# Expert tiles by token half: 39 tiles each, a 24-buffer ring, and the sum of the first half moved in among the tiles of the second

### Which function is being tuned?

```python
for t in range(4):                                   # attention rounds
    xc = x_ctx * mask[:, :, None]
    joint = concat([x, xc, (x @ w_pl.T + b_pl) * (xc @ w_pc.T + b_pc)])
    q, k, v = ...                                    # from joint; k and v scaled per sequence
    score = where(adj == r, q @ w1[r] + k @ w2[r])   # one of four edge types per pair
    prob = softmax(where(adj > 0, leaky(score), -9e15))
    x_ctx = concat([xc, prob @ v]) @ w_mu.T + b_mu
h = concat([x, x_ctx]) @ w_cb.T + b_cb
# experts: 4096 tokens, E = 8, F = 512, top 2
probs = softmax(h @ gate_w.T);  topk_probs, topk_idx = top_k(probs, 2)
hidden = relu(einsum('th,ehf->tef', h, w1) + b1)
all_out = einsum('tef,efh->teh', hidden, w2) + b2
out = x + sum(all_out[topk_idx] * topk_probs)
```

### What does the change do?

The row regions, the counts and the list of tiles are made for each token half by itself; each half has a fixed number of tiles, 64 / 2 + 7 = 39, so there are 78. All tile loops are written out. The rings of tile inputs and of results have 24 buffers instead of 16. GpSimd stores tiles 0 to 9, then sends the 32 scatters of the second half in one run, then stores the rest. The gate and list steps of the second half sit behind the bias additions of tiles 0 to 22 on VectorE. The first half's results are read back before the load of tile 63 and summed on VectorE behind tiles 45 to 77; the second half is summed at the end. In the last two rounds of the second group GpSimd makes its two small copies for a quarter (`step_weights`) one quarter ahead, before the split of the present quarter's scores, and sends one scatter in each of the first eight quarters and two in each of the next twelve.

```diff
@@ constants
-MT = -(-(KTOP * TOK // 128 + E - 1) // 8) * 8
 ALPHA = 0.2
 BIG = 9000000000000000.0
 HT = NT // 2
-SPAN = TOK // 128 + 1
+SPAN = HT + 1
+REGION = E * SPAN + 1
+LT = KTOP * HT + E - 1
+WORDS = -(-LT // 8)
+MT = 2 * LT
 ROW = D + 1
-RING = 16
-EARLY = 24
+RING, HR = 24, 16
+FIRST_SENT = (GROUPS * STEPS - 2) * UNITS
 NONE = 2 * KTOP * TOK
 AC = 2 * TYPES
...
@@ buffers
-        yb = [spare[:, j * D:(j + 1) * D] for j in range(RING)]
-        w1t = [spare[:, RING * D + j * F:RING * D + (j + 1) * F] for j in range(2)]
-        hT = [spare[:, RING * D + (2 + j) * F:RING * D + (3 + j) * F] for j in range(2)]
+        w1t = [spare[:, HR * D + j * F:HR * D + (j + 1) * F] for j in range(2)]
+        hT = [spare[:, HR * D + (2 + j) * F:HR * D + (3 + j) * F] for j in range(2)]
-        xg = [spare2[:, j * ROW:(j + 1) * ROW] for j in range(RING)]
+        spare3 = vac_all[:, :, :, :].rearrange("p u b d -> p (u b d)")
+        spare4 = xs_all[:, :, :].rearrange("p u d -> p (u d)")
+        yb = [(spare if j < HR else spare4)[:, j % HR * D:(j % HR + 1) * D] for j in range(RING)]
+        xg = [(spare2 if j < HR else spare3)[:, j % HR * ROW:(j % HR + 1) * ROW] for j in range(RING)]
+        payf = pay[:, :, :, :].rearrange("p k t d -> p (k t d)")
+        HQ = HT // SG
+        yin = [(payf if q < HQ else w1f)[:, q % HQ * YW:(q % HQ + 1) * YW].rearrange(
+        xe_s = nc.dram_tensor("expert_inputs", [2 * REGION, 128, ROW], fp32, kind="Internal").ap()
...
@@ tile ring, list words
+        def ring(i):
+            return i % RING
+        def lap(i):
+            return i // RING
+            def __init__(self, eng):
+                self.eng, self.words = eng, {}
+            def __call__(self, i):
+                h, s = i // LT, i % LT
+                word = h * WORDS + s // 8
+                if word not in self.words:
+                    if s == 0:
+                        self.eng.wait_ge(s_te, h + 1)
+                    self.words.pop(word - 2, None)
+                    self.words[word] = self.eng.value_load(te[0:1, word:word + 1], min_val=0, max_val=E ** 8 - 1)
+                return (self.words[word] >> (3 * (s % 8))) & (E - 1)
...
@@ sync engine
+            def load(i):
+                h, s = i // LT, i % LT
+                if s == 0:
+                    sp.wait_ge(s_te, h + 1)
+                    sp.wait_ge(s_fill, 16 * (2 + (h + 1) * E))
+                    for j in range(UNITS):
+                        sp.wait_ge(s_disp[j], 64 * (h + 1))
+                if i >= RING:
+                    sp.wait_ge(s_sy[ring(i)], 16 * lap(i))
+                q = sp.value_load(tq[0:1, h, s:s + 1], min_val=0, max_val=2 * REGION - 1)
+                sp.dma_start(xg[ring(i)], xe_s[bass.ds(q, 1), :, :].rearrange("q p d -> (q p) d")).then_inc(s_g[ring(i)], 16)
+            def results(h):
+                for j in range(RING):
+                    sp.wait_ge(s_sy[j], 16 * len(range(j, (h + 1) * LT, RING)))
+                for q in range(h * HQ, (h + 1) * HQ):
+                    sp.dma_start(yin[q], y_s[:, q * SG:(q + 1) * SG, :, :]).then_inc(s_yr[q], 16)
+            fill_ends(0)
+            for i in range(8):
+                load(i)
+            sp.wait_ge(s_grr, GROUPS * UNITS)
+            sp.wait_ge(s_mur, GROUPS * T * UNITS)
+            sp.wait_ge(s_pn, GROUPS * T * UNITS)
+                sp.dma_start(xres[q], x_t[q]).then_inc(s_xr, 16)
+            for i in range(8, MT):
+                if i == LT - 7:
+                    fill_ends(1)
+                if i == LT + RING:
+                    results(0)
+                load(i)
+            for h in range(2):
+                if h == 1:
+                    results(1)
+                for q in range(h * HQ, (h + 1) * HQ):
+                    sp.wait_ge(s_o, q + 1)
+                    sp.dma_start(out_t[q], xres[q]).then_inc(s_out, 16)
...
@@ tensor engine, tiles
+            x_transpose(0)
+            x_transpose(1)
+            up(0)
+            up(1)
+            x_transpose(2)
+            expert = Experts(pe)
+            for i in range(MT):
+                if i + 2 < MT:
+                    up(i + 2)
+                if i + 3 < MT:
+                    x_transpose(i + 3)
+                down(i, expert(i))
+                if i == 6:
+                    tile_counts(1, PS[7], GROUPS * T * UNITS)
+                if i == 8:
+                    positions(1, PS[3], PS[2], GROUPS * T * UNITS)
+                if i == 17:
@@ scalar engine
+            expert = Experts(act)
+            x_out(0)
+            x_out(1)
+            hidden(0, expert(0))
+            x_out(2)
+            hidden(1, expert(1))
+            for i in range(MT):
+                if i + 3 < MT:
+                    x_out(i + 3)
+                if i + 2 < MT:
+                    hidden(i + 2, expert(i + 2))
+                if i == 0:
+                    gate_exp(1)
+            for q in range(HQ, NT // SG):
...
@@ gpsimd
+            def ahead(p, t):
+
+                return p == 1 and isinstance(t, int) and t >= 2
+
+            def sent(i):
+
+                k = i - FIRST_SENT
+                if k < UNITS:
+                    return range(k, k + 1)
+                return range(2 * k - UNITS, min(2 * k - UNITS + 2, HT * KTOP))
+
             def quarter(u, p, t, i):
                 ve, pf, _ = behind(u, p, t, CTX)
-                if entering(i):
+                if entering(i) and not ahead(p, t):
                     step_weights(u, p, t, i, entry(p, t))
+                after = (u + 1, t) if u < UNITS - 1 else (0, t + 1)
+                if ahead(p, after[1]) and after[1] < T:
+                    step_weights(after[0], p, after[1], i + 1, False)
                 if entering(i):
                     split_scores(u, i)
                 if ending(u, p, t, CTX):
                     row_targets(pf * UNITS + ve)
-                if p == 1 and isinstance(t, int) and t >= 2:
-                    for k in range(KTOP):
-                        dispatch(0, (t - 2) * UNITS + u, k)
+                if isinstance(i, int) and i >= FIRST_SENT:
+                    for one in sent(i):
+                        dispatch(0, one // KTOP, one % KTOP)
             pool.wait_ge(s_rc[1], 16)
             stages(pool, quarter)
-            def store(i, n):
+            def store(i):
                 pool.wait_ge(s_y, i + 3)
                 pool.sem_inc(s_turn, 1)
-                g.indirect_dma_start(y_d, bass.IndirectOffsetOnAxis(ap=xgi[ring(i, n)], axis=0), yb[ring(i, n)], None,
-                                     bounds_check=KTOP * TOK - 1, oob_is_err=False).then_inc(s_sy[ring(i, n)], 16)
-
-            def block_of(word, i, count, left):
-                for n in range(count):
-                    if isinstance(word, int) and word < 2:
-                        for k in range(KTOP):
-                            dispatch(1, i + n, k)
-                    store(i + n, n)
-            expert_tiles(pool, block_of)
+                g.indirect_dma_start(y_d, bass.IndirectOffsetOnAxis(ap=xgi[ring(i)], axis=0), yb[ring(i)], None,
+                                     bounds_check=KTOP * TOK - 1, oob_is_err=False).then_inc(s_sy[ring(i)], 16)
+
+            for i in range(10):
+                store(i)
+            for t in range(HT):
+                for k in range(KTOP):
+                    dispatch(1, t, k)
+            for i in range(10, MT):
+                store(i)
@@ vector engine
+                v.tensor_copy(w1t[i % 2], w1s[:, bass.ds(e, 1), :].rearrange("p e f -> p (e f)")).then_inc(s_w1t, 1)
+            def first_choice(t):
+                q, b = t // SG, t % SG
+                dve.wait_ge(s_yr[q], 16)
+                v.scalar_tensor_tensor(xres[q][:, b, :], yin[q][:, b, 0, :], gk[:, t:t + 1, 0], xres[q][:, b, :],
+                                       ALU.mult, ALU.add).then_inc(s_o1, 1)
+            def second_choice(t):
+                q, b = t // SG, t % SG
+                dve.wait_ge(s_o1, t + 1)
+                one = v.scalar_tensor_tensor(xres[q][:, b, :], yin[q][:, b, 1, :], gk[:, t:t + 1, 1], xres[q][:, b, :],
+                                             ALU.mult, ALU.add)
+                if b == SG - 1:
+                    one.then_inc(s_o, 1)
+            def between_tiles(i):
+                if i < 6:
+                    for step in range(*((0, 2), (2, 5), (5, 8), (8, 11), (11, 14), (14, 17))[i]):
+                        gate_choice(1, step)
+                elif i == 8:
+                    gate_choice(1, 17)
+                elif 10 <= i < 12:
+                    for step in range(18 + (i - 10) * 3, 21 + (i - 10) * 3):
+                        gate_choice(1, step)
+                elif 12 <= i < 16:
+                    for step in range((i - 12) * 3, min((i - 11) * 3, 11)):
+                        tile_list(1, step)
+                elif 19 <= i < 23:
+                    for step in range((i - 19) * 3, min((i - 18) * 3, 10)):
```

(138 more changed lines are left out.)

182 lines of the change are left out of this document (23 added, 159 removed).

### What does the profiler show before the change?

The page is one execution under the profiler, slowest core; times in us unless marked ns, Lnnn a source line. Parts: engine busy times, 40 slices in busy tenths (PEclk is TensorE's granted clock), DMA queues, the critical chain, the costliest instruction groups (busy, mean ns, idle before and its releaser), DMA issues.

```text
span 576.3 us, 12742 instructions
## 1 busy us (share of the span) xinstructions
PE 464.4 (81%) x3168; PEld 389.5 (68%) x3201; DVE 358.0 (62%) x1055; ACT 306.8 (53%) x1107; POOL 224.6 (39%) x547
## 2 busy tenths in 40 slices
PE   5377899999999998997777788779960799999920
PEld 4256677777778876775555466669960699999920
DVE  4359899999879998996665566364530133333327
ACT  1014567676765665664444345546640366666635
POOL 0323332322222222324555455017777545445420
PEclk9779999999999998998888999979995699999975
DMA  8910000002101100000000000162222232221049
GB/s 260 361 67 18 3 1 1 1 18 59 34 28 33 52 2 2 2 1 19 19 19 29 18 19 24 44 183 76 70 79 71 84 88 66 63 62 56 28 150 295
DMA packets 35115, 36.08 MB, mean 63 GB/s; under 512 B 5097, under 2 KB 31116, under 8 KB 34672
## 3 DMA queue, kind: packets, MB, share of 16 engines
q1 hardware_dynamic: 30080, 21.98, 13.3%
q0 software_dynamic: 4688, 9.23, 4.4%
q10 hardware_dynamic: 288, 4.19, 1.8%
HBM read 24.85 MB, written 11.64 MB: 63 GB/s over the span
## 4 chain that ended last, share of the span: by engine, by line
PE 69%; issue 9%; DVE 6%; DMA 5%; POOL 5%; ACT 2%; SPq 2%; DVEq 0%; POOLq 0%; ACTq 0%
PE ps L474 64%; PE ps L563 2%; POOL expert_inputs L869 2%; DMA rcb<-rcb_d 2%; DMA w2s<-expert_rows 2%; PE ps L672 1%; POOL expert_rows L908 1%; ACT pay L719 1%; PE ps L545 1%; PE ps L592 1%; POOL loc L853 1%; DMA ad<-adj 1%; DVE Kef L1330 1%; DVE sc L1201 1%; PE ps L546 1%
## 5 line engine op out<-in xcount | busy, mean ns | idle before, releaser
L719 ACT ACTIVATE eqn<-ps,b1s 128x128 f32<-128x128 f32 x288 | 82.6, 368 | 50.0 <-PE ps L474 49.1
L1201 DVE TENSOR_REDUCE sc<-ps 128x128 f32<-128x512 f32 x128 | 87.2, 681 | 12.9 <-PE ps L474 6.3
L908 POOL DMA_INDIRECT expert_rows<-eqn,wx x72 | 70.5, 979 | 56.7 <-DVE eqn L1313 44.3
L474 PE MATMUL ps<-wx,xc 128*128 128x136 f32 x256 | 54.4, 295 | 41.1 <-issue 22.9
L869 POOL DMA_INDIRECT expert_inputs<-pay,posi x64 | 65.6, 1025 | 46.3 <-DVE posi L1042 23.5
L1313 DVE TENSOR_TENSOR eqn<-ps,b2s 128x128 f32<-128x128 f32 x72 | 21.0, 292 | 99.6 <-PE ps L474 98.2
L474 PE MATMUL ps<-xt,eqn 128*128 128x128 f32 x576 | 81.3, 286 | 1.6 <-DVE eqn L1283 1.5
L474 PE MATMUL ps<-w2s,eqn 128*128 x576 | 78.2, 280 | 0.8 <-ACT eqn L719 0.7
L474 PEld LDWEIGHTS ps<-wx,xc 128*128 128x128 f32 x256 | 42.6, 195 | 50.1 <-issue 44.4
L882 POOL CAST parts<-vac 128x16 bf16<-128x16 f32 x64 | 12.6, 197 | 162.7 <-DVE vac L1219 162.7
L474 PEld LDWEIGHTS ps<-xt,eqn 128*128 128x128 f32 x576 | 72.7, 198 | 2.8 <-issue 1.9
(11 more groups left out here) (176 smaller groups left out, 900.3 us busy)
## 6 DMA issues: line engine op xcount, KB each, us to landing
wx<-expert_inputs SPq DMA_DIRECT2D x72, 64.5 KB, 1.8
xs<-xT SPq DMA_DIRECT2D x16, 128.0 KB, 2.7
mk<-mask SPq DMA_DIRECT2D x16, 128.0 KB, 3.5
ad<-adj SPq DMA_DIRECT2D x16, 128.0 KB, 3.0
w1s<-w ACTq DMA_DIRECT2D x1, 2048.0 KB, 11.5
w2s<-w ACTq DMA_DIRECT2D x1, 2048.0 KB, 16.7
w1s<-expert_rows SPq DMA_DIRECT2D x4, 512.0 KB, 4.9
w2s<-expert_rows SPq DMA_DIRECT2D x4, 512.0 KB, 8.2
```

The costliest lines, as they stand in the source:

```text
L474: return nc.tensor.matmul(o, l, r, start=start, stop=stop, **k)
L719: return nc.scalar.activation(o, i, f, **k)
L908: g.indirect_dma_start(y_d, bass.IndirectOffsetOnAxis(ap=xgi[ring(i, n)], axis=0), yb[ring(i, n)], None, bounds_check=KTOP * TOK - 1, oob_ ...
L1201: v.tensor_reduce(sc[v_ % 2][:, b, :], ps_s[b][:, :].rearrange("p (r j) -> p j r", r=TYPES), AX.X, ALU.max).then_inc(s_sm, 1)
```

### What were the times without the change?

| | |
|---|---|
| median of 3 runs | 577.26 us (577.17 to 580.08) |
| the profiled execution, its time / its span | 578.18 us / 576.3 us |
| mean granted clock of TensorE | 0.925 |
| PE, DVE, ACT, POOL busy | 464.4, 358.0, 306.8, 224.6 us |
| PE, POOL busy in 202.8 to 260 us (57.2 us) | 53.75, 15.83 us |
| PE, POOL busy in 260 to 345 us (85 us) | 64.81, 44.31 us |
| PE work of the last drain quarter, end | 375.2 us |
| first row of steady tile work on the chain of waits | 386.09 us |
| PE waits for a tile's load (tile 24) | 23.2 us, once, until 450.3 us |
| last PE row on the chain, end | 548.7 us |
| last piece of `expert_rows` read back, on the chain | 8.67 us, from 558.22 us |

### Faster or slower?

The edit saved 7.2% of the run time.

The changed kernel takes 537.85 us (median of 4, 536.02 to 537.94), the kernel before 578.67 us (median of 4): a ratio of 0.928 (95% interval 0.924 to 0.933). The profiled execution has a span of 535.9 us against 576.3.

What follows compares the result with a forecast made beforehand. Bounds taken: GpSimd pacing the quarters, the start of the tiles, and the tiles with their hole. Terms -26 -6 +11.5 -11 +6 -5 = -30.5 us from 577 gave 547 us, 8 times in 10 between 534 and 561.

Steps and rivals of the forecast that it cites:

- the order of GpSimd's work in 16 quarters: Quarters from 260 us on: GpSimd's copies behind two scatters pace them; copies a quarter ahead save some 26 us over 16.
- Start of the tiles: From 375.2 to 386.1 us VectorE does routing first; spread over the tiles, about 6 us of that goes.
- Six more tiles: Among the tiles: TensorE takes 1.9 us a tile, so six more add 11.5 us.
- The hole among the tiles: TensorE's 23.2 us hole from scatters and stores becomes 11 to 12 us at tile 34, so 11 less.
- A new stall of 6 us among the tiles: Among the tiles: first half read back near 111 us, VectorE wants it at 102, TensorE loses some 6 us.
- The end: At the end of the kernel, four pieces instead of eight are read and summed: 5 us less.
- The side on which I feared to be wrong: GpSimd still paces quarters (5 us saved), the 23 us hole stays, late read-back costs 15 us: about 588 us; slower 0.03.

### Why was the prediction right, and where its terms missed?

The prediction was 547 us with a range of 534 to 561; measured were 537.85 us against 578.67 before. The time lies inside the range but 9 us under the forecast, near its lower end: four terms came out 2 to 7 us better than forecast, three 1 to 4 us worse.

**Main cause: the order of GpSimd's work in 16 quarters, forecast 26 us, measured 30.5 us.** A quarter is the work on one unit of two sequences in one attention round. Before, GpSimd did, in each of these quarters, its two small copies, the split of the scores and two indirect scatters of 1.3 us each. TensorE's next value product needs the copies, VectorE's result of that product starts the next split, and so everything stood in one ring: 6.4 us a quarter, where the quarters without scatters took 4.0. Moving only the copies ahead of the split, one quarter early, took the kernel from 578.64 to 548.16 us with all scatters kept. Halving the scatters in eight of the quarters without moving the copies gave 9.1 us, about one scatter's 1.28 us for each of the eight. The mechanism was right; the term was mis-sized, first of all by its own arithmetic. Eight quarters at 4.3 us and eight at 4.5 to 5 us, from 6.4 us each, save 28 to 32 us and not 26; in the traces the stretch became 31.3 us shorter with the copies moved alone and 33.1 us in the whole change. The quarter itself was put too long: I read 4.4 us for GpSimd's work off a quarter whose second scatter took 1.24 us, while 0.97 us is usual, and with the copies ahead a quarter took 4.06 us, as long as those without scatters. A small part of the gain is TensorE's clock, which no term had. The granted clock was 0.76 to 1.00 in the quarters of the kernel before, where TensorE stood idle in front of each value product, and 1.00 with the copies ahead. Fifteen of those quarters took 96.5 us in all; at the 6.2 us of those whose clock was 1.00 they would have taken 93 us, so by this estimate the clock gave 3 to 4 us.

The Trainium skill's page "Perfetto Trace Analysis" (section "DMA Instruction — SWDGE (GPSIMD)") says that such an instruction ends in the profile when its descriptors are written, not when the data has moved. The trace agrees, with 0.97 us on GpSimd and 2.4 us from a scatter's issue to its landing; the next one starts 1.28 us after the one before, ahead of that landing.

**Start of the tiles, forecast 6 us, measured 4.7 us.** Of the 11 us between the last gate transposes and steady tiles, 6.5 remain. They are the transposes and first products of the first tiles, with waits of 0.8 us for a tile's load and 0.6 us for ScalarE.

**Six more tiles, forecast 11.5 us, measured 14.3 us.** The surplus of 2.8 us was not in the sum. With the second half's routing (gate) steps between the tiles, the first 30 tiles took 2.12 us each, where the forecast had 1.92. TensorE's longer waits in them were 1.9 us for a tile whose load stood behind the loads of x, 0.9 us for tile weights and 0.6 us for a count of the routing, both of VectorE. With the routing put back ahead of the tiles the same 30 took 4.2 us less, which returned the 4.3 us of the earlier start. Spreading the routing therefore bought nothing: without it everything behind the attention part was 3.0 us shorter in the trace, as the wait for the late tile shrank too, from 9.2 to 5.5 us.

**The hole among the tiles, TensorE's wait for a late tile: forecast 11 us less, measured 14.0 us less (23.2 to 9.2 us).** The step that set it was read right: tile 34 needs the buffer of store 10, which stands behind 32 scatters. I had the reload 72 us after the first tile's start and the demand at 61; they came at 76 and 67, both late because of the slower tiles. With 16 buffers instead of 24 the wait ended at the same 426.5 us and was 24.2 us long; that kernel took 557.63 us, 19.8 us more. Its trace shows 15 us more in this wait and a second wait of 4.8 us, for a load behind writes of row ends.

**A new stall of 6 us among the tiles: this step failed.** I held that VectorE would want the first half's results at tile 45, before they could be read back. The sums begin at tile 61, because the half has 16 token tiles, not 32. The results were asked for at 462.3 us and first used at 488.4 us, and nothing waited. Without this term the sum would have been 541 us.

**The end, forecast 5 us less, measured 7.2 us less.** The size was near. The rows put it on the read-back of four pieces instead of eight after the last store: the piece on the chain landed in 3.68 instead of 8.67 us and was issued 2.9 us sooner after TensorE's last row on the chain. No run read all eight at the end beside the changed kernel, so this is read off the traces and not tested. With the first half's sum put back to the end, and its read-back kept ahead of the last store, the kernel took 538.07 us, the same. So the sum's place among the tiles is worth nothing; VectorE had over 7 us free while it waited for the last read-back.

The side on which I feared to be wrong, GpSimd still pacing the quarters, did not come about. The profiled execution lost 4.3 us in the attention part, ahead of the first gate transposes and of everything that the change touches, which no term of mine had; it is treated at the end.

### What carries over to other kernels?

Where an engine that is only half busy feeds the busy ones, look at the order inside its turn: 0.4 us of copies behind 2.6 us of scatters cost 30 us over 16 quarters, and the page gave most of it as "issue" in front of TensorE's value product (22.9 of 41.1 us idle), without naming GpSimd. Work that only has to be finished somewhere is not always worth weaving into a tight loop: moving the sum of the first half in among the tiles changed nothing (538.07 against 537.85 us), as VectorE was idle at the end anyway, and the routing steps cost the tiles what they gave at the start. A ring of buffers has to last through the longest run of other work that stands ahead of what frees a buffer, here 32 scatters of 1.28 us.

### What did the runs show of the hardware?

- GpSimd sends indirect scatters of 128 rows at 1.28 us each, 0.97 us busy and 0.30 us between, in a run of 32 as in pairs; the first one behind another operation has 0.51 us before it. In the changed kernel they land 2.4 us after issue (median). The Trainium skill's page "DMA: Bandwidth & Descriptors" (anatomy of a DMA on the GpSimd path) gives such a DMA about 2.0 us fixed plus its bytes at 436 GB/s; for 64.5 KB that makes about 2.15 us as an estimate, and the rows are close.
- When TensorE starts again after a wait among the tiles, its first 16 matmuls take 3.7 to 3.8 us (granted clock 0.50), where 16 later ones take 1.79 us (1.00). It was so after waits of 4.8, 5.5, 9.2, 23.2 and 24.2 us.
- The first stretch differs between kernels that do the same there. TensorE's granted clock in the changed kernel and in the one with the routing first, by windows (start:end length, busy of PE, PEld, DVE, ACT, POOL, clock):

```profile
30.00:40.00 10.00, 7.82 (x32) 6.37 (x33) 4.30 (x15) 0.85 (x2) 2.80 (x10) 0.50 0.16 54
50.00:60.00 10.00, 9.84 (x51) 7.71 (x51) 6.73 (x22) 3.56 (x14) 2.37 (x10) 0.74 0.04 13
```

```profile
30.00:40.00 10.00, 7.54 (x38) 5.62 (x36) 6.00 (x21) 1.70 (x4) 2.79 (x10) 0.73 0.11 35
50.00:60.00 10.00, 8.26 (x57) 6.36 (x57) 8.98 (x32) 5.93 (x21) 3.05 (x8) 1.00 0.00 1
```

Between 20 and 30 us TensorE was busy for only 1.3 us in the changed kernel and 1.9 us in the other. It then worked at 1.2 GHz (0.50) through 30 to 40 us in the changed kernel and at a mean of 0.73 in the other; the first gate transposes came at 167.8 and 162.9 us. The stretch of 50 to 60 us divides the eight traces: the three kernels whose first gate transposes came at 167.1 to 168.3 us had a clock of 0.71 to 0.76 there, the other five (162.9 to 164.6 us) had 1.00. About 1.5 us of a late start is regained where the second group of sequences begins (a quarter of 4.4 instead of 5.9 us), so that some 3.4 us of the 6.3 us between these two kernels is this, and not the routing. There is one trace of each kernel, and what decides it stays open; differences of this size between such kernels should not be put down to an edit behind that stretch.
